# Forming du times B for two neighbouring units in one VectorE instruction, one scan ahead of use

### Which function is being tuned?

```python
u = silu(conv1d(xi) + conv_b)
dt, Bm, Cm = split(u @ x_proj_w.T)
delta = softplus(dt * dt_proj_w + dt_proj_b)
A = -exp(A_log)
def step(h, inputs):                      # over the 3136 positions
    d_t, u_t, B_t, C_t = inputs
    dA = exp(d_t[..., None] * A)
    h = h * dA + (d_t * u_t)[..., None] * B_t[:, None, :]
    return h, einsum('gdn,gn->gd', h, C_t)
y = (ys + u * D) * silu(z)
```

### What was edited?

`drive` is called for even units only. It waits for the spread of units j and j+1, multiplies both PSUM banks in one instruction of 128 x 896 elements (B broadcast over the two), and counts two. It is now issued behind scan j-2, so that scan j-1 stands between it and the scan that first reads it. Before, product j+1 stood ahead of scan j. The tables of slots, the lead of the spread (three units) and the four banks stay.

```diff
-LEAD = {"du": 3, "decay": 2, "drive": 1, "load": 6}
+LEAD = {"du": 3, "decay": 2, "drive": 2, "load": 6}
...
         def drive(v, n, j):
-            v.wait_ge(S["du_spread"], n * UN + j + 1)
+            v.wait_ge(S["du_spread"], n * UN + j + 2)
             if j == 0:
                 v.wait_ge(S["bc_ready"], n * 2 + 1)
-            du = drives(j % 4)
-            v.tensor_tensor(du, du, bsp[:, n % 2, 0, :], ALU.mult).then_inc(S["dbu_done"], 1)
+            du = ps[:, DU_BANK + j % 4:DU_BANK + j % 4 + 2, 2:T + 2]
+            v.tensor_tensor(du, du, bsp[:, n % 2, 0:1, :].to_broadcast([P, 2, T]), ALU.mult).then_inc(S["dbu_done"], 2)
...
-            for j in range(LEAD["drive"]):
+            for j in range(0, LEAD["drive"], 2):
                 drive(v, 0, j)
...
             for tile in range(TILES):
                 for j in range(UN):
+                    scan(v, tile, j)
                     n, i = later(tile, j + LEAD["drive"])
-                    if n < TILES:
+                    if i % 2 == 0 and n < TILES:
                         drive(v, n, i)
-                    scan(v, tile, j)
```

### What does the profiler show before the change?

The page is one execution under the profiler, slowest core; times in us unless marked ns, Lnnn a source line. Parts: engine busy times, 40 slices in busy tenths (PEclk is TensorE's granted clock), DMA queues, the critical chain, the costliest instruction groups (busy, mean ns, idle before and its releaser), DMA issues.

```text
span 1723.8 us, 22430 instructions; the slowest of 8 cores (1718.7 to 1723.8 us)
## 1 busy us (share of the span) xinstructions
PE 1525.9 (89%) x8114; PEld 1133.1 (66%) x8114; DVE 1238.4 (72%) x1878; ACT 751.5 (44%) x1316; POOL 533.3 (31%) x302
## 2 busy tenths in 40 slices
PE   8999998999999978887888888888888788888887
PEld 8999998999999833433444444444444366666666
DVE  6777777765555569999999999999999951111111
ACT  0000000543333177776777677767777423322111
POOL 0000000000000037676766766667766530000000
PEclk9999999999999988898999999999999999999999
DMA  6755553362222057866767676766767600000000
GB/s 196 251 189 183 186 184 129 81 163 94 94 94 97 1 135 165 192 148 173 179 152 180 148 184 160 176 154 166 184 137 199 166 1 1 1 1 1 12 33 33
DMA packets 113887, 216.40 MB, mean 126 GB/s; under 512 B 27888, under 2 KB 100464, under 8 KB 113776
## 3 DMA queue, kind: packets, MB, share of 16 engines
q1 hardware_dynamic: 108880, 188.41, 41.8%
q10 hardware_dynamic: 4896, 26.56, 3.8%
HBM read 165.13 MB, written 36.93 MB: 117 GB/s over the span
## 4 chain that ended last, share of the span: by engine, by line
PE 51%; DVE 24%; issue 21%; ACT 2%; DMA 1%; DVEq 0%; PEldq 0%; PEld 0%; POOL 0%; SPq 0%; ACTq 0%; POOLq 0%
PE ps L262 31%; PE ps L847 14%; DVE ps L615 13%; DVE pv L863 4%; DVE da L629 2%; PE ps L432 1%; DVE ds L544 1%; PE ps L649 1%; DVE ds L538 1%; DVE parts L567 1%; PE ps L602 1%; DMA y_pairs<-yout 1%; DVE yg L657 1%; PE ps L700 1%; ACT xpad L1111 0%
## 5 line engine op out<-in xcount | busy, mean ns | idle before, releaser
L262 PE MATMUL ps<-xparts,signs 128*128 128x392 f32 x3072 | 568.0, 347 | 4.7 <-ACT signs L1080 4.0
L262 PEld LDWEIGHTS ps<-xparts,signs 128*128 128x128 f32 x3072 | 566.4, 189 | 6.1 <-ACT signs L1080 4.5
L638 POOL TENSOR_TENSOR room<-da,bsp 128x896 f32<-128x896 f32 x224 | 449.7, 2008 | 230.0 <-DVE da L629 191.1
L629 DVE TENSOR_TENSOR_SCAN da<-da,ps 128x449 f32<-128x449 f32 (+1 forms) x448 | 479.9, 1071 | 0.0
L602 PE MATMUL ps<-stack,seld 128*128 128x448 f32 x448 | 230.0, 518 | 119.9 <-DVE da L629 111.8
L602 PEld LDWEIGHTS ps<-stack,seld 128*128 128x128 f32 x448 | 87.1, 196 | 341.3 <-DVE da L629 294.4
L615 DVE TENSOR_TENSOR ps<-ps,bsp 128x448 f32<-128x448 f32 x448 | 271.9, 607 | 3.3 <-PE ps L602 3.0
L607 ACT ACTIVATE da<-da,nega 128x448 f32<-128x448 f32 x448 | 272.2, 662 | 2.9 <-DMA da<-delta_copy 2.2
L847 PE MATMUL ps<-pv,early 128*128 128x112 f32 x1650 | 225.8, 282 | 51.6 <-DVE pv L863 51.0
L847 PEld LDWEIGHTS ps<-pv,early 128*128 128x128 f32 x1650 | 196.5, 191 | 95.8 <-DVE pv L863 94.9
L863 DVE SCALAR_TENSOR_TENSOR pv<-ps,R 128x112 f32<-128x112 f32 x220 | 67.9, 309 | 263.1 <-PE ps L847 263.1
(11 more groups left out here) (121 smaller groups left out, 1212.4 us busy)
## 6 DMA issues: line engine op xcount, KB each, us to landing
da<-delta_copy SPq DMA_DIRECT2D x448, 224.0 KB, 5.5
xpad<-in_x_pairs SPq DMA_DIRECT2D x31, 841.0 KB, 5.3
y_pairs<-yout ACTq DMA_DIRECT2D x30, 784.0 KB, 5.1
yin<-y_pairs SPq DMA_DIRECT2D x30, 784.0 KB, 4.7
stack<-parts SPq DMA_DIRECT2D x224, 56.0 KB, 4.2
delta_copy<-dlt SPq DMA_DIRECT2D x28, 224.0 KB, 2.0
y_nchw<-yout SPq DMA_DIRECT2D x8, 392.0 KB, 5.7
early<-in_x_own SPq DMA_DIRECT2D x14, 224.0 KB, 5.8
```

The lines of the kernel that those rows point to most:

```text
L262: mm = pe.matmul(ps[:, b * QT + q, 0:QN], signs[:, layer, kx * 2 + ab, :], xparts[:, b, part, q * QR + ab:q * QR + ab + QR, kx:kx + W], st ...
L629: v.tensor_tensor_scan(a, a, d, start, ALU.mult, ALU.add).then_inc(S["scan_done"], 1)
L638: g.tensor_tensor(prod[:, j % 8:j % 8 + 2, :], elements(j, 2, n), bsp[:, n % 2, 1:2, :].to_broadcast([P, 2, T]), ALU.mult).then_inc(S["pro ...
```

### How fast was the old version?

| | of the slowest core |
|---|---|
| time of the profiled execution | 1725.54 us |
| span in the profile | 1723.8 us |
| VectorE busy | 1238.4 us (72%) |
| TensorE matmul busy | 1525.9 us (89%) |
| from 1100 to 1300 us of the span (inside the state-space stage): VectorE busy | 199.91 us of 200 |
| the same: TensorE, ScalarE, GpSimd busy | 172.22, 144.88, 136.89 us |
| the same: granted TensorE clock | 0.97 |

### What was expected?

The prediction took VectorE to bound the state-space stage, busy for 199.91 of 200 us. Its terms summed as 1725.6 - 10 (gain) + 24 (waits) = 1739 us; it predicted 1738 us, range 1719 to 1752 us.

### What happened to the run time?

Run time went up by 1.1%.

The changed kernel took 1746.01 us (median) against 1726.1 us before, runs interleaved on one chip; the ratio is 1.011, with a 95% interval of 1.0098 to 1.0122.

The account below looks back on a forecast made before the run.

Parts of the forecast that it names:

- The direction and the mechanism: Whole kernel: slower, since VectorE's waits for TensorE's spread 5 outweigh the saved instructions; chance of slower by over 0.2% 0.74.
- The gain of joining: VectorE's products in the state-space stage: each saved instruction is worth about 0.045 us, 224 of them give 10 us.
- The wait at pair (4, 5): VectorE waits for spread 5: 1.2 us a tile, about 0.6 us in 12 tiles, about 24 us over some 26 tiles.
- The chain it rests on: TensorE from scan 15's end to spread 5: 5.1 us, hanging on scan 15 and GpSimd's last product, unmoved by the change.
- One reading in this step: Pair (4, 5) needs the spread of unit 5 behind scan 2, where before it was needed two scans later.
- at the other slots I find TensorE just in time: Pairs other than (4, 5): TensorE's spreads arrive in time, so no wait was added to the sum.
- The reverse of the forecast: TensorE has spread 5 ready when VectorE asks, only the gain is left, about 1715 us; faster by over 0.2%: chance 0.18.

### Why was the prediction right, and which of its terms were off?

**The direction and the mechanism held.** The forecast was 1738 us, slower, because a pair of products has to wait for the later of two spreads that TensorE makes, while the shorter work of VectorE is worth less than that wait. The kernel took 1746.01 us for 1726.1, ratio 1.011 (1.0098 to 1.0122). The main cause of the loss is the wait for a late spread: VectorE was idle for 1.0 us in the state-space stage before and for 34.5 us after, 21.5 us of them before pair (4, 5), whose second spread stands on TensorE behind three taps and a sum that can start only when scan 15, and GpSimd's product of it, have ended. The waits of that pair had been forecast at 24 us. Moving one tap of 0.75 us behind that spread brought the changed kernel to 1729.2 us, ratio 1.0014 (1.0004 to 1.0025), while the same move in the kernel before left it at 1725.4 and 1726.3 us.

**The gain of joining was sized well.** The prediction took 0.51 us from start to start of a product, not the 0.61 us that it lasts, and left 0.045 us for each instruction saved, 10 us in all. Measured: 232.9 us of such distances before and 221.4 after, 11.5 us, or 52 ns for each of 223. The Trainium skill, page "VectorE: DVE Perf Modes", section "The TRN2 errata", gives (N+151)/0.96 ns as the duration of an fp32 tensor_tensor add of N elements. Applied to the products here, which read one operand from PSUM, that is 624 and 1091 ns, an estimate; the trace agrees within 3%, with 607 and 1080 ns. Whoever took the fixed 157 ns of that formula for the saving would have forecast 35 us, three times what came.

**The wait at pair (4, 5) was sized well, as a sum.** The forecast was 1.2 or 0.6 us a tile and 24 us in all; 21.5 us were measured. The chain it rests on, from the end of scan 15 to the end of spread 5, had been read from one tile of the kernel before as 5.1 us, and to be unmoved by the change. That held: its mean over the tiles is 5.1 to 5.2 us before and 5.0 to 5.2 us after. That the one tile was an average one was luck, as its granted clock over those 5.1 us was 0.84. The waits are spread otherwise than forecast: on one core mostly 0.45 to 1.0 us, none in 8 of 28 tiles, and 1.2 to 3.1 us in six tiles in which the granted clock, over the 6 us before the pair, was only 0.61 to 0.79 on average (four shorter waits had 0.75 to 0.80 too). In the longest wait the first two taps took 3.1 us in place of 1.5, at a granted clock of 0.50. The same chain took 4.4 us in a tile with a granted clock of 1.00, and the forecast had priced it at one clock.

One reading in this step was off without touching its sum. The forecast said that the product of unit 5 had needed its spread two scans later before. It was one scan, one product and the gate (L657) later, 2.0 us in all: in the kernel before scan 2 of that tile ended at 1185.72 us, spread 5 at 1185.70, and product 5 started at 1187.68. The sum also comes to 1739.6 us, where 1739 and then 1738 were written.

**The step that failed: "at the other slots I find TensorE just in time".** It stood in the sum at zero, and cost 12 to 13 us: 5.0 before pair (12, 13), 3.7 before (14, 15), 2.1 before (10, 11), 1.4 before (2, 3), 0.6 before (0, 1). Just in time is no reserve, and the missing time had two sources. On the five cores every wait before pairs (2, 3), (10, 11) and (12, 13) came at the end of 4 us in which the granted clock was below 0.95 on average, mostly 0.5 to 0.7. Before pair (14, 15) 2.6 of the 3.7 us came at 0.95 or more: there TensorE's queue was simply longer than VectorE's way to the pair. A wait of 0.50 us before pair (12, 13), at 1185.38 us, and one of 0.33 us before pair (14, 15), at 1188.78, lie at the ends of these two stretches of one tile (the granted clock, 0.57 and 1.00, behind the busy times; TensorE, the first of them, is busy all the time in both):

```profile
1181.00:1185.00 4.00, 4.00 (x15) 1.20 (x15) 3.88 (x5) 4.00 (x10) 2.05 (x2) 0.57 0.80 177
1185.00:1189.00 4.00, 4.00 (x25) 2.74 (x23) 3.29 (x4) 0.43 (x1) 3.35 (x2) 1.00 0.61 154
```

One wait at the lower clock is seen whole in the changed kernel, before pair (10, 11): after the row sum of slot 6 (L863) TensorE runs the ten matmuls of a recurrent step in 2.41 us, where the ones of slot 3 took 1.26 us.

```profile
1201.43 1.26 PE L847 MATMUL ps<-pv,ws_down 128*128 128x112 f32 x10
...
1208.39 2.41 PE L847 MATMUL ps<-pv,ws_down 128*128 128x112 f32 x10 [0.78 <-DVE pv L863]
...
1210.49 0.72 PE L602 MATMUL ps<-stack,seld 128*128 128x448 f32 x1
...
1211.31 1.10 DVE L615 TENSOR_TENSOR ps<-ps,bsp 128x896 f32<-128x896 f32 x1 [1.09 <-PE ps L602]
```

The windows of the two stretches, with the granted clock behind the busy times:

```profile
1200.00:1204.00 4.00, 4.00 (x24) 2.52 (x22) 4.00 (x5) 2.98 (x4) 2.03 (x2) 1.00 0.95 232
...
1208.00:1211.00 3.00, 2.60 (x11) 2.60 (x12) 2.22 (x4) 3.00 (x8) 1.66 (x2) 0.57 0.58 144
```

At a granted clock of 0.57, most of that stretch at the lower level of 1.2 GHz, after idle times of 0.39, 0.29 and 0.78 us between 1205 and 1208 us, the step takes 1.15 us more, as much as the 1.09 us wait that follows. In another tile of the same core the same step took 1.34 us, and the pair behind it started without a wait. The clock fell in the kernel before as well (some of its spreads took 0.74 us in place of 0.47), but there the second product asked for its spread a scan later.

**A gain that wasn't foreseen made up for part of it.** The second step of the softplus (L544) took 19.3 us of VectorE's time in the stage before and 13.8 after; see below. With the other small shifts VectorE's work fell by about 14 us, not 10. So the sum that came is 34.5 - 1.0 of waits less 14 of work, or 19.4 us of stage, against 24 less 10 forecast. That the forecast was only 8 us short of the time is in part luck: about 13 us of waits that it had at zero were met by 4 us of work that it did not foresee and by 2.5 us of waits before pair (4, 5) that did not come.

**The reverse of the forecast did not happen.** It was that TensorE would close up and have spread 5 ready in time, for 1715 us. With a tap of 0.75 us moved behind spread 5, VectorE was still idle for 16.4 to 21.3 us of the stage (cores 4 to 7), more than the 14 us of work saved. Whether a schedule that clears the rest would show that saving was not tried.

### What carries over to other kernels?

Joining two instructions joins their waits: the pair starts at the later of the two inputs, and that input is asked for earlier than before. So before joining work on the bounding engine, price the fixed cost by the distance between starts, and look in every slot, not only the worst, at what the producing engine has queued ahead of the second input. Here one fixed task moved behind it was worth about 17 us, while putting the joined instruction directly in front of its reader cleared every such wait and cost 43 us in the dependence instead.

### What did the runs show of the hardware that was not expected?

With each pair of products directly ahead of the scan that reads it, that scan starts 1.19 us after the start of the 1.08 us product (mean of 223); in the changed kernel, where another scan stands between them, the instruction behind the product starts 0.99 us after it. Dependence on the neighbour costs 0.19 us, nearly four times the 52 ns that a saved instruction gives back.

The softplus step L544 reads two operands from SBUF. In the kernel before it started inside GpSimd's product (L638) in 26 of 28 tiles (core 3): in 13 of them about 0.49 us before that product's end, and then it lasted 0.95 to 1.0 us; in the other 13 about 0.18 us before it, and then 0.66 us. In the changed order a pair stands between scan 14 and it, GpSimd has at most 0.1 us left by then, and it lasts 0.61 us. The timeline before, then after:

```profile
1203.89 2.33 POOL L638 TENSOR_TENSOR room<-da,bsp 128x896 f32<-128x896 f32 x1 [0.92 <-DVE da L629]
...
1205.73 0.98 DVE L544 SCALAR_TENSOR_TENSOR ds<-ds,dexp 128x448 f32<-128x448 f32 x1
```

```profile
1191.00 2.32 POOL L638 TENSOR_TENSOR room<-da,bsp 128x896 f32<-128x896 f32 x1 [1.29 <-DVE da L629]
...
1193.28 0.61 DVE L544 SCALAR_TENSOR_TENSOR ds<-ds,dexp 128x448 f32<-128x448 f32 x1
```

Before, GpSimd ends at 1206.22, 0.49 us after L544 has started, and L544 ends 0.49 us behind that; after, GpSimd has 0.04 us left when L544 starts. From 700 to 1460 us of the span its mean went from 817 to 614 ns. The Trainium skill, page "SBUF — State Buffer", section "Who interferes with whom", says that a VectorE instruction with two SBUF inputs contends with a GpSimd instruction that reads SBUF, and that the order of issue decides which of the two is blocked. The rows agree with it: L544, the later of the two, ends 0.48 to 0.49 us behind GpSimd's product, whether 0.49 or 0.18 us of that product were left when it started. With the changed kernel's pair done as two products of 448 columns at the same place L544 also had 612 ns, so this gain comes from the order of the instructions and not from joining them.
